# A Mamba-style block over 16 images: projection of a pair moved a cycle further ahead, row products among the output products, and the next segments ahead of the output

### Which function is being tuned?

```
x = x + L0(gn(x))          # a gate per channel, from the image's mean: x * scale
x = x + L1(gn(x))
def L1(x):                 # x: (16, 256, 32, 32), N = 1024 tokens, fp32
    x_ssm, res, gate = split(silu(in_proj_w @ x + b), 3)         # 3 x 256 channels
    xf  = silu(conv1d_depthwise(x_ssm, taps=3) + dw_b)
    dbc = dbc_w @ xf + dbc_b                   # 2 heads x (dt, B[8], C[8])
    xf, dt, B, C = gather(.., perm[head])      # tokens in another order
    h_t = exp(dt*A) h_(t-1) + dt*B x_t ;  y_t = C h_t + D x_t    # 8 states
    y = gather(y, inverse perm)
    y = y * silu(gate) + res
    return silu(out_proj_w @ y + b)
```

### Which lines change?

Both images of pair i+2 are projected and convolved in cycle i, between the result products and the residual's. The row products of the first image of pair i+2 go one tile at a time between the output units of cycle i. Softplus, the segments of head 0, their exponentials and the factors of pair i+1 move ahead of the output of cycle i; the products of decays and C (`token_products`) are split off and put between the two scans. The rows of the second image open the next cycle, in two halves. ScalarE takes the exponentials of head 1 ahead of the first four gate units, which stand together. GpSimd issues the scatter before it scales x. No size changes.

```diff
--- before.py
+++ after.py
@@ -379,8 +379,8 @@
                                                        v(pcur, (par * NB + b) * PRM_W + PRM_P + ct, (1, 1)), 0.0, ALU.mult, ALU.add)
                     last.then_inc(x_scaled, 1)
 
-            def scatter(i, tiles):
-                for nt in tiles:
+            def scatter(i):
+                for nt in range(NT):
 
                     if nt % BIAS_TILES == 0:
 
@@ -395,9 +395,9 @@
                         pool.indirect_dma_start(
                             out=xt_d.ap(), out_offset=bass.IndirectOffsetOnAxis(ap=idx[:, k:k + 1], axis=0),
                             in_=v(stage, (nt * H + h) * ROW, (1, ROW)), in_offset=None).then_inc(rows_scattered, 16)
-                    if nt == NT - 1:
-
-                        hold(rows_scattered, 256 * i + 32 * (nt + 1))
+
+            def scattered(i):
+                hold(rows_scattered, 256 * (i + 1))
 
             def gather(i, h):
                 hold(y_stored[h], 16 * (i + 1))
@@ -412,17 +412,20 @@
                 hold(y_gathered[h], 128 * (i + 1))
 
             def cycle(i):
+                if i < PH - 1:
+                    scatter(i + 1)
                 if i < PH - 2:
                     scale_x(i + 2)
                 if i < PH - 1:
-                    scatter(i + 1, range(NT))
+                    scattered(i + 1)
                 for h in range(H):
                     gather(i, h)
 
             scale_x(0)
             scale_x(1)
             hold(ranks_ready, 1)
-            scatter(0, range(NT))
+            scatter(0)
+            scattered(0)
             for i in range(PH):
                 cycle(i)
 
@@ -519,12 +522,12 @@
                                                 scale=v(small, ANEG + h * S + s, (1, 1)))
                 last.then_inc(ee_ready, 1)
 
-            def rows_out(i, b):
-
-                if b == 0:
+            def rows_out(i, b, tiles=range(NT)):
+
+                if b == 0 and tiles[0] == 0:
 
                     wait(act, rows_scattered, 256 * i)
-                for nt in range(NT):
+                for nt in tiles:
                     act.wait_ge(x_full, i * X_U + b * NT + nt + 1)
                     o = nt * H * ROW
                     nc.scalar.copy(v(stage, o + b * P, (ROW, H), (1, P)), v(tp[nt % 2], 0, (P + HK, H), (1, P)))
@@ -598,37 +601,27 @@
                                                     bias=v(pcur, o + PRM_B + ct, (1, 1)), scale=v(pcur, o + PRM_S + ct, (1, 1)))
                     last.then_inc(x1_ready, 1)
 
-            def output(i, b):
-
-                act.wait_ge(z_ready, i * 4 + 3 + b)
-                for ot in range(CT):
-                    for nt in range(2):
-                        k = b * 4 + ot * 2 + nt
-                        act.wait_ge(o_full, i * O_U + k + 1)
-                        nc.scalar.activation(v(rs, (b * CT + ot) * N + nt * HALF, (1, HALF)), pj[k % 4][:, :], ACT.Silu,
-                                             bias=v(small, OUTB + ot, (1, 1))).then_inc(o_drained, 1)
+            def output(i, units):
+
+                for k in units:
+                    b, ot, nt = k // 4, k // 2 % 2, k % 2
+                    if k % 4 == 0:
+                        act.wait_ge(z_ready, i * 4 + 3 + b)
+                    act.wait_ge(o_full, i * O_U + k + 1)
+                    nc.scalar.activation(v(rs, (b * CT + ot) * N + nt * HALF, (1, HALF)), pj[k % 4][:, :], ACT.Silu,
+                                         bias=v(small, OUTB + ot, (1, 1))).then_inc(o_drained, 1)
 
             def cycle(i):
-                par, nxt = i % XB, (i + 1) % XB
-                more = i < PH - 1
-                decays(i, 0)
-                if more:
-                    for ot in range(CT):
-                        project(i + 1, nxt, 1, ot)
-                        first_tap(i + 1, 1, ot)
-                    rows_out(i + 1, 0)
-                turned(i, 0, range(0, AHEAD))
-                if more:
-                    convolved(i + 1, 1)
-                if i:
-                    gate(i, par, range(0, 2))
+                par = i % XB
+                more, beyond = i < PH - 1, i < PH - 2
                 if more:
                     rows_out(i + 1, 1)
+                turned(i, 0, range(0, AHEAD))
                 decays(i, 1)
+                if i:
+                    gate(i, par, range(0, 4))
                 turned(i, 0, range(AHEAD, 4 + AHEAD))
                 result(i, 0, 0)
-                if i:
-                    gate(i, par, range(2, 4))
                 turned(i, 0, range(4 + AHEAD, 8))
                 result(i, 0, 1)
                 if i:
@@ -639,18 +632,24 @@
                     for b in range(NB):
                         for ct in range(CT):
                             gate_again(i, b, ct)
+                if beyond:
+                    for b in range(NB):
+                        for ot in range(CT):
+                            project(i + 2, (i + 2) % XB, b, ot)
+                            first_tap(i + 2, b, ot)
+                    convolved(i + 2, 0)
+                if more:
+                    softplus(i + 1)
                 residual(i, par)
-                if i < PH - 2:
-                    for ot in range(CT):
-                        project(i + 2, (i + 2) % XB, 0, ot)
-                        first_tap(i + 2, 0, ot)
+                if beyond:
+                    convolved(i + 2, 1)
                 x_again(i, par)
                 if more:
-                    softplus(i + 1)
-                output(i, 0)
-                output(i, 1)
-                if i < PH - 2:
-                    convolved(i + 2, 0)
+                    decays(i + 1, 0)
+                for k in range(O_U):
+                    output(i, (k,))
+                    if beyond:
+                        rows_out(i + 2, 0, (k,))
 
             for ot in range(CT):
                 project(0, 0, 0, ot)
@@ -667,11 +666,15 @@
             for b in range(NB):
                 for ct in range(CT):
                     gate_again(0, b, ct)
-            for ot in range(CT):
-                project(1, 1, 0, ot)
-                first_tap(1, 0, ot)
+            for b in range(NB):
+                for ot in range(CT):
+                    project(1, 1, b, ot)
+                    first_tap(1, b, ot)
+            for b in range(NB):
+                convolved(1, b)
+            rows_out(1, 0)
             softplus(0)
-            convolved(1, 0)
+            decays(0, 0)
             for i in range(PH):
                 cycle(i)
 
@@ -1001,10 +1004,9 @@
                 nc.vector.tensor_tensor(v(cblk, 0, (CPT * S, Q), (S, CPT), (1, S)), v(bc8, CS, (S, Q), (0, CPT), (1, S)),
                                         const("chunk", (0, Q), (1, CPT), (0, S)), ALU.mult).then_inc(cblk_ready, 1)
 
-            def token_weights(i, h):
+            def token_products(i, h):
 
                 ih = i * H + h
-                at = ih * 6
                 dve.wait_ge(ee_ready, ih + 1)
                 dve.wait_ge(crow_in, 16 * CPT * (i + 1))
                 for b in range(NB):
@@ -1012,6 +1014,11 @@
                         v(big, W_OFF + b * NT * L, (Q * L, S), (L, NT), (1, L)),
                         v(big, SEG + b * NT * L, (EEW, S), (L, NT), (1, L)),
                         v(crow, h * NT * L * S * NB + b, (NB, S), (L * S * NB, NT), (S * NB, L)), ALU.mult).then_inc((m_step, w_ready)[b], 1)
+
+            def token_weights(i, h):
+
+                ih = i * H + h
+                at = ih * 6
                 dve.wait_ge(m_step, at + 1)
                 dve.wait_ge(w_ready, ih + 1)
                 W = v(big, W_OFF, (Q * L, S), (L, Q), (1, L))
@@ -1062,37 +1069,43 @@
                     nc.vector.tensor_tensor(x_view(par, b, ot), x_view(par, b, ot), v(rs, (b * CT + ot) * N, (1, N)),
                                             ALU.add).then_inc(out_ready, 1)
 
-            def cycle(i):
-                more = i < PH - 1
-                if i < PH - 2:
-                    take_params(i + 2)
+            def begin(i):
                 factors(i, 0)
                 turned_factors(i, 0)
+
+            def cycle(i):
+                more, beyond = i < PH - 1, i < PH - 2
+                if beyond:
+                    take_params(i + 2)
                 scans(i, 0, 0)
+                token_products(i, 0)
+                scans(i, 0, 1)
                 if more:
-                    convolve(i + 1, 1)
                     add_bias(i + 1, 0, 0, NT)
-                scans(i, 0, 1)
+                    add_bias(i + 1, 1, 0, BIAS_TILES)
+                    add_bias(i + 1, 1, BIAS_TILES, BIAS_TILES)
                 token_weights(i, 0)
-                if more:
-                    add_bias(i + 1, 1, 0, BIAS_TILES)
                 weights_block(i, 0)
-                if more:
-                    add_bias(i + 1, 1, BIAS_TILES, BIAS_TILES)
                 factors(i, 1)
+                token_products(i, 1)
                 token_weights(i, 1)
```

(69 more changed lines are left out.)

### What did one profiled run look like?

One profiled execution on the slowest core, in us unless ns is written; L12 is line 12 of the kernel. 1 busy time (PEld: TensorE's weight loads), 2 busy tenths in 40 slices (PEclk: granted clock), 3 DMA queues, 4 the chain that ended last, 5 costly groups with the idle time before them and its releaser, 6 DMA issues.

```text
span 1019.8 us, 10957 instructions
## 1 busy us (share of the span) xinstructions
PE 826.6 (81%) x3732; PEld 530.8 (52%) x3732; DVE 587.8 (58%) x1112; ACT 610.0 (60%) x1105; POOL 342.4 (34%) x292
## 2 busy tenths in 40 slices
PE   2016776778999999899989898999988998977797
PEld 0013434663477447654666456744774466535563
DVE  5982624843686168806792479436861668155814
ACT  4932666625874587556765577368744776543554
POOL 0003061364037503752346215740475006520050
PEclk9555997989999998999899999899899999976999
DMA  8900029146913783376617590469137722755132
GB/s 312 414 10 0 1 93 170 42 152 178 194 53 136 215 107 148 106 216 95 189 36 218 131 220 24 162 174 168 78 134 209 93 88 102 220 89 112 42 119 88
DMA packets 109818, 136.12 MB, mean 133 GB/s; under 512 B 40761, under 2 KB 90434, under 8 KB 109762
## 3 DMA queue, kind: packets, MB, share of 16 engines
q1 hardware_dynamic: 97474, 99.61, 39.5%
q0 software_dynamic: 12288, 35.80, 10.7%
HBM read 82.83 MB, written 53.61 MB: 134 GB/s over the span
## 4 chain that ended last, share of the span: by engine, by line
PE 29%; POOL 25%; DVE 16%; issue 12%; DMA 10%; ACT 6%; SPq 1%; POOLq 0%; DVEq 0%; ACTq 0%
POOL xt_scratch L395 16%; PE pj L1306 11%; POOL crow L409 9%; DMA crow<-yt_scratch,idx 6%; PE pj L1184 4%; PE st L1226 4%; DVE big L1011 3%; PE tp L1201 3%; ACT big L518 2%; PE tp L1203 2%; DMA xt_scratch<-stage,idx 2%; DVE big L1018 2%; DVE big L1023 2%; ACT xf L501 1%; DVE rs L750 1%
## 5 line engine op out<-in xcount | busy, mean ns | idle before, releaser
L1184 PE MATMUL pj<-xb,inw 128*128 128x512 f32 x768 | 345.8, 602 | 9.4 <-ACT rs L551 4.8
L395 POOL DMA_INDIRECT xt_scratch<-stage,idx x128 | 168.5, 1316 | 214.6 <-issue 181.8
L1184 PEld LDWEIGHTS pj<-xb,inw 128*128 128x128 f32 x768 | 143.9, 193 | 173.4 <-issue 160.4
L409 POOL DMA_INDIRECT crow<-yt_scratch,idx x128 | 121.8, 952 | 166.6 <-DMA yt_scratch<-rs 70.4
L1049 DVE TENSOR_TENSOR gt<-tp,gt 128x512 f32<-128x512 f32 x64 | 41.2, 684 | 232.7 <-PE tp L1296 232.3
L378 POOL TENSOR_SCALAR xb<-xb,pcur 128x1024 f32<-128x1024 f32 x32 | 51.9, 1635 | 270.0 <-DMA xb<-in_x 169.9
L1306 PE MATMUL pj<-gt,outw 128*128 128x512 f32 x256 | 113.9, 600 | 4.5 <-DVE gt L1056 4.2
L906 DVE SCALAR_TENSOR_TENSOR xf<-xs,small,xf 128x1024 f32<-128x1024 f32 x64 | 92.0, 1456 | 26.1 <-ACT xf L494 25.0
L541 ACT COPY ch<-tp 128x256 f32<-128x256 f32 x128 | 43.0, 387 | 95.6 <-PE tp L1238 95.1
L1247 PE MATMUL pj<-xp,mblk 128*128 128x128 f32 x512 | 77.5, 300 | 26.9 <-ACT gt L568 16.4
L1226 PE MATMUL st<-bblk,xp 128*128 128x64 f32 x512 | 70.8, 299 | 28.1 <-DVE bblk L992 21.9
(11 more groups left out here) (193 smaller groups left out, 1217.4 us busy)
## 6 DMA issues: line engine op xcount, KB each, us to landing
xb<-in_x SPq DMA_DIRECT2D x26, 1024.0 KB, 8.1
xp<-xt_scratch SPq DMA_DIRECT2D x8, 2048.0 KB, 11.7
crow<-cd_scratch SPq DMA_DIRECT2D x64, 256.0 KB, 12.4
yt_scratch<-rs SPq DMA_DIRECT2D x16, 1024.0 KB, 4.8
out<-xb SPq DMA_DIRECT2D x16, 1024.0 KB, 8.7
xp<-xt_scratch SPq DMA_DIRECT2D x8, 272.0 KB, 8.2
xt_scratch<-stage,idx POOLq DMA_INDIRECT x128
crow<-yt_scratch,idx POOLq DMA_INDIRECT x128, 2.7
```

The source lines that it names most:

```text
L395: pool.indirect_dma_start(out=xt_d.ap(), out_offset=bass.IndirectOffsetOnAxis(ap=idx[:, k:k + 1], axis=0), in_=v(stage, (nt * H + h) * ROW ...
L409: pool.indirect_dma_start(out=v(crow, k * NB * P, (1, NB * P)), out_offset=None, in_=yt_d.ap()[0:(h + 1) * N], in_offset=bass.IndirectOffs ...
L1184: last = nc.tensor.matmul(o[:, :], v(inw, ct * 3 * C + col + ot * P, (1, P)), x_view(par, b, ct, nt * HALF, HALF), start=(ct == 0), stop=( ...
```

### How long did it take before?

| what | before |
|---|---|
| median of 3 runs | 1024.35 us (1020.9 to 1032.33) |
| profiled execution, its own time | 1021.63 us |
| its span in the trace | 1019.8 us |
| mean granted TensorE clock | 0.908 of full speed |
| TensorE matmul busy | 826.6 us (81%) |
| ScalarE busy | 610.0 us (60%) |
| VectorE busy | 587.8 us (58%) |
| GpSimd busy | 342.4 us (34%) |

### What was expected?

TensorE, with gaps, was taken to bound the repeated cycle, GpSimd's chain arriving at the same moment. About 12 us from six cycles, 4 from the first and 5 from the last gave 1024 - 21 = 1003 us, range 978 to 1034.

### What happened to the run time?

Faster: a run takes 2.7% less time than it did.

Ten runs of the changed kernel have a median of 994.11 us (988.0 to 996.76), against 1022.93 us before: a ratio of 0.9725, 95% interval 0.9688 to 0.9762. The profiled execution spans 994.9 us where the one before spans 1019.8. TensorE's busy time fell from 826.6 to 812.1 us though it does the same 3732 matmuls, so 14.5 of the 24.9 us are matmuls that ran faster, and 10.4 us are idle time.

A forecast was written before the change was run, and what follows sets the result against it.

The forecast's parts named there:

- two gaps: TensorE's gaps of 2.39 us ahead of the chunk sums and 2.35 us ahead of the second image's result products go.
- GpSimd's gathers: The second gather landed at 684.0, just ahead of the output at 687.44; an earlier scatter and 7 us more projection cover it.
- up to 10 us of removed gaps and slow clock: Per cycle: gaps of 2.39 and 2.35 us removed, plus about 3 us each time for slow matmuls after them.
- two small waits that vanish: Two unnamed small waits in a cycle, set against the new costs; net gain 1 to 3 us in each cycle.
- new waits of about 4, 2 and 1 us: TensorE at third row tile 4; head 0's results for head 1's exponentials 2; softplus ahead of residual drains 1.
- about 3 us of clock: A drop of TensorE's granted clock that may follow the longest new wait, costing about 3 us.
- The first cycle: Gains about 4 us, since projection and rows move into idle time.
- The last cycle: Gains about 5 us, since the wait at its opening goes.
- The strongest way to lose: ScalarE's order lengthens both new waits by some 3 us, slow stretches following: 3 us more per cycle than before, about 1043 us.

### Why was the prediction right?

The prediction gave 1003 us with a range of 978 to 1034 and a chance of 0.60 for faster; the kernel took 994.11 us. The gain was 28.8 us between the medians and 24.9 us between the profiled executions, where 21 us were forecast: 12 in the repeated cycles, 4 in the first and 5 in the last.

**The main cause.** TensorE, which bounds the repeated cycle, had two gaps in it with slow matmuls behind each: 2.39 us ahead of the chunk sums, while the decay segments' exponentials and factors were made, and 2.35 us ahead of the second image's result products. The changed kernel makes those exponentials and factors under the output products of the cycle before, and one gap with a slow stretch is left, 4.59 us at the third row tile. Over the five middle cycles the same matmuls took 485.3 us instead of 500.4, while idle time rose by 1.6 us. With the segments, exponentials and factors alone put back behind the output, the kernel took 1023.71 us, a ratio of 0.9988 to the kernel before: TensorE then stood 7 us ahead of the chunk sums in each cycle, and a middle cycle was 3.5 us longer. So the gain needs this part. It is not shown that this part earns the gain alone, since the rest of the change took away the projection that had covered the wait.

**The bound.** The prediction took TensorE and its gaps as the bound, and GpSimd's gathers as a chain that arrived at the same moment and would leave the path. Both held. GpSimd's share of the chain of waits fell from 25% to 0%, and TensorE's waits for gathers from 18.1 us to none. That alone is not enough: with the segments put back those waits were 1.18 us, with no time gained. But it belongs to the account. The one middle cycle of the kernel before that had no gather wait took 106.96 us, 0.8 us more than the changed kernel's average; so by this row most of the middle cycles' gain would be missing had the gathers never been waited for. This is an estimate from one cycle.

**The sum for a middle cycle.** It set up to 10 us of removed gaps and slow clock, and two small waits that vanish, against new waits of about 4, 2 and 1 us and about 3 us of clock, for a net 1 to 3 us. Measured: 4.59 us at the third row tile, 1.47 us at the gate and 1.19 us at the residual, whose drains now stand behind softplus on ScalarE (softplus stood ahead of the output before the change too). Some 2.4 us of clock followed the first wait, and none the second. The net is 2.7 us on average, and 16.3 us in the six cycles where about 12 were forecast. A run with the four passes over x spread behind the output units shows the cause of the new wait: it took 952.91 us, with a cycle 6.9 us shorter, of which 4.5 us were the wait.

**The two ends were mis-sized, and that they cancelled is luck.** The first cycle was to gain 4 us, since projection and rows move into idle time. It lost 3.2 us. The moved work stands ahead of the first softplus on ScalarE and VectorE, so softplus begins late: its table load starts at 169.14 us, although VectorE had the input ready at 163. The first segments start at 173.8 us instead of 162.5. The stretch from there to the first output products takes 91.7 us as before (91.8), although TensorE has less to do in it; its granted clock there is 0.83 instead of 0.92. TensorE's row at the first segments was, in the kernel before:

```profile
162.52 1.22 PE L1210 MATMUL sg<-rseg,cst 128*128 128x256 f32 x2 [16.79 <-DVE rtot L956]
```

and after:

```profile
173.79 1.22 PE L1225 MATMUL sg<-rseg,cst 128*128 128x256 f32 x2 [5.17 <-DVE rtot L959]
```

TensorE's idle time was the waiting engine's, not spare time of the engines it waited for.

The last cycle was to gain 5 us, by the loss of its opening wait, and gained 11.8. The opening wait was worth about that: with it put back, the cycle was 4.3 us longer, the moved segments left out. The other 7.4 us were not in the sum. In the run with that wait put back, the later waits of 3.73 us for VectorE's weights and 2.35 us for the gate had shrunk to 0.77 us and nothing. In the changed kernel itself a gate wait of 5.74 us came instead, and idle time fell by 5.2 us over the cycle. The rest is TensorE's busy time, 79.17 to 71.59 us, 1 us of it moved segments: the granted clock rose from 0.88 to 0.96, where before even the second block of chunk sums behind the opening wait took 3.67 us for 1.89. The prediction priced that cycle's wait, and not its clock. In the cycle before it a gather wait of 6.92 us went, not counted either, but the waits of 4.59 and 3.0 us that came in its place left 2.9 us of it.

**The strongest way to lose** was that ScalarE's order would make the new waits longer by 3 us, each with a slow stretch. The trap was rightly placed: that order is what holds the changed kernel back. Its size was that of the estimate, though, and behind the gate wait of 1.47 us the products ran at full speed.

The Trainium skill, "TensorE: Matmul & The Clock Gate", section "What's actually happening", says that the array runs at 1.2 GHz or 2.4 GHz, half or full rate, and that idleness brings it down. The traces agree: a row product takes 0.88 us behind the 4.59 us wait and 0.44 us elsewhere, and with the passes over x spread, where that wait is gone, a cycle has a granted clock of 1.00.

### What carries over to other kernels?

When TensorE is nearly full, list its idle gaps and look at the matmuls behind each: a gap can cost more than its own length, as worked out here from the traces. Against the 94.6 us that TensorE is busy in a cycle at full speed throughout, one gap of 4.59 us cost 2.4 us more in slow matmuls, one of 6.99 us 3.6 us, and the two gaps of 2.39 and 2.35 us together 5.5 us; behind a gap of 1.47 us no matmul was slow. Length alone does not set the price: behind the gate wait of 2.35 us eight products took 2.07 us in the middle cycles and 1.16 us in the last one, so the matmuls behind the gap have to be read. One gap fewer can thus pay even at the same idle total. When a chain through another engine is hidden under TensorE's work, check what that engine's program puts ahead of the next PSUM drain, and move behind the drains whatever nobody waits for (here the four passes over x: with them moved the kernel took 0.9285 of the time before instead of 0.9725). Work moved into TensorE's idle time at the start is free only if the engine that TensorE waits for does not have to serve it first.

### What did the runs show of the hardware?

GpSimd's elementwise passes and VectorE's passes with two tensor inputs slow each other down: four GpSimd passes over 128 x 1024 took 7.46 us instead of 4.41 when they met VectorE's weights, and VectorE's 256-wide passes 1.22 us instead of 0.48 and 0.42. The Trainium skill, "SBUF — State Buffer", section "SBUF: two separate sides", says that the two share a pair of ports that one instruction holds at a time, and names VectorE operations with two SBUF inputs among those that take it; the trace agrees, with 3.1 us more on VectorE's path to the weights in the cycle read. The kernel before had this overlap with the convolution (7.43 us for four passes that take 5.11 us alone), and in the changed kernel they take 5.12 us.

Each switch of ScalarE's function table in the stretches read took 1.28 us, and an operation whose data was ready started 0.01 to 0.02 us behind it.
